# Order of transfers, three column slots and new places of the units in a stack of graph layers

**Trace summary.** How to read it: one execution, slowest core, us unless ns; L and a number is a source line. 1 busy time by engine, 2 the same in 40 slices (tenths; PEclk the granted TensorE clock), 3 DMA queues, 4 the chain that set the end, 5 groups by cost and what they waited for, 6 DMA issues and landing times.

```text
span 2123.8 us, 26081 instructions
## 1 busy us (share of the span) xinstructions
PE 1923.7 (91%) x9544; PEld 766.9 (36%) x9544; DVE 1102.2 (52%) x1982; ACT 848.6 (40%) x1143; POOL 408.3 (19%) x1416
## 2 busy tenths in 40 slices
PE   3767999979999799997999899997999979999998
PEld 2332333323433243333433334432344323333332
DVE  5667544664456544565445654465544654446302
ACT  4772455125552155512554235532355224551000
POOL 1451122111220122200222012211122111221000
PEclk6898999989999899998999999998999989999999
DMA  5993588967889488893888948898488966887100
GB/s 151 277 292 100 178 277 272 350 210 228 278 277 360 145 272 273 266 396 114 290 275 286 372 130 277 277 312 321 158 272 280 333 245 203 274 284 313 46 1 10
DMA packets 387376, 513.74 MB, mean 242 GB/s; under 512 B 49330, under 2 KB 311474, under 8 KB 372914
## 3 DMA queue, kind: packets, MB, share of 16 engines
q1 hardware_dynamic: 383744, 511.76, 72.0%
q10 hardware_dynamic: 3506, 0.33, 0.1%
HBM read 390.40 MB, written 121.63 MB: 241 GB/s over the span
## 4 chain that ended last, share of the span: by engine, by line
PE 71%; DVE 11%; SPq 5%; DMA 5%; ACT 4%; issue 2%; ACTq 1%; POOL 0%; DVEq 0%; POOLq 0%
PE pacc L739 44%; PE kacc L680 11%; PE strip L651 8%; DVE nat L545 4%; DVE nat L552 4%; SPq L343 3%; PE logits L667 3%; ACT col L430 3%; DMA turned_adj<-col 2%; PE strip L710 2%; DMA nat<-in_adj 2%; PE pacc L717 2%; SPq L337 1%; PE pacc L689 1%; SPq L313 1%
## 5 line engine op out<-in xcount | busy, mean ns | idle before, releaser
L739 PE MATMUL pacc<-aT,stat 128*64 128x512 f32 x4096 | 942.2, 598 | 5.0 <-DVE stat L591 3.8
L545 DVE TENSOR_TENSOR nat<-nat,col 128x1024 f32<-128x1024 f32 x224 | 274.6, 1226 | 578.6 <-ACT col L430 577.5
L739 PEld LDWEIGHTS pacc<-aT,stat 128*64 128x64 f32 x4096 | 273.9, 137 | 532.1 <-issue 511.0
L430 ACT ACTIVATE col<-strip 128x1024 f32<-128x1024 f32 x224 | 229.4, 1024 | 508.8 <-PE strip L651 385.9
L651 PE MATMUL strip<-ident,col 128*128 128x128 f32 x2048 | 290.9, 287 | 105.0 <-ACT col L430 59.0
L651 PEld LDWEIGHTS strip<-ident,col 128*128 128x128 f32 x2048 | 228.8, 145 | 302.5 <-issue 187.6
L420 ACT ACTIVATE nat<-nat 128x1024 f32<-128x1024 f32 x256 | 269.1, 1051 | 161.4 <-DMA nat<-in_adj 107.5
L552 DVE SCALAR_TENSOR_TENSOR nat<-nat,logits 128x1024 f32<-128x1024 f32 x240 | 293.0, 1221 | 11.1 <-ACT logits L435 3.1
L367 POOL TENSOR_TENSOR tiny<-kdeg 128x1 f32<-128x1 f32 x128 | 24.9, 194 | 1375.4 <-DVE nat L552 1375.4
L680 PE MATMUL kacc<-nat,xs 128*64 128x512 f32 x1024 | 255.1, 623 | 5.9 <-POOL xs L383 5.9
L739 PE MATMUL pacc<-aT,hm 128*64 128x512 f32 x1024 | 248.3, 637 | 6.8 <-issue 6.8
(11 more groups left out here) (92 smaller groups left out, 1129.1 us busy)
## 6 DMA issues: line engine op xcount, KB each, us to landing
col<-in_adj SPq DMA_DIRECT2D x256, 512.0 KB, 6.4
nat<-in_adj SPq DMA_DIRECT2D x256, 512.0 KB, 7.1
turned_adj<-col SPq DMA_DIRECT2D x224, 512.0 KB, 7.6
aT<-turned_adj SPq DMA_DIRECT2D x56, 2048.0 KB, 16.4
xb<-in_x SPq DMA_DIRECT2D x8, 512.0 KB, 5.4
out<-xb SPq DMA_DIRECT2D x16, 256.0 KB, 9.7
aT<-in_L_gnn_U ACTq DMA_DIRECT2D x1, 128.0 KB, 5.7
aT<-in_L_gnn_Wm ACTq DMA_DIRECT2D x6, 16.0 KB
```

The lines of the kernel that those rows point to most:

```text
L430: nc.scalar.activation(to, strip[:, :], ACT.Copy).then_inc(turned_ready, 1)
L545: nc.vector.tensor_tensor(rows, rows, turned_rows, ALU.add).then_inc(sum_ready, 1)
L739: mm = nc.tensor.matmul(pacc[g][e * C:(e + 1) * C, :], rows[:, t, :], tiles_of(aT[:, t, g * PAIR:(g + 1) * PAIR], e), start=(first and t = ...
```

**Timings so far.**

| | before |
|---|---|
| median of 3 runs | 2126.42 us (2123.79 to 2127.65) |
| profiled execution, its time | 2125.68 us |
| its span | 2123.8 us |
| mean granted TensorE clock | 0.961 of full |
| TensorE busy with matmuls | 1923.7 us (91%) |
| VectorE, ScalarE, GpSimd busy | 1102.2, 848.6, 408.3 us |
| transfers | 513.74 MB, mean 242 GB/s |

**Reference program.**

```python
h = relu(layernorm(x))                       # before each layer
# layer 0
K = 0.5 * (adj + adj.T) * sigmoid(U @ U.T);  d = rsqrt(max(K.sum(-1), 1e-12))
x = x + w_scale * ((K * d[:, None] * d[None, :]) @ h)
# layer 1
x = x + ((adj + I) @ h) / (adj + I).sum(-1)
# layer 2: three convolutions, relu behind the first two
h = adj @ (h @ Wm.T) + h @ Ws.T + b
x = x + h
# layer 3
x = x + (adj / max(adj.sum(-1), 1)) @ h
```

**Patch.** The first two stores of turned half strips of a batch are issued right behind the last refill of the batch before, ahead of its output stores. The columns have three slots instead of two (five in the head), the loads ahead of a body are ordered anew, and one column's issue moves ahead of the last refill. The units stand behind other groups, so do some products (`kprod`), the norm of the next x and the rows of layer 0. The weights are loaded by SyncE between units 4 and 9 of the head and turned behind unit 9, and no longer by ScalarE first and behind unit 3; their scale is copied by ScalarE in place of VectorE. In the head the first half of x is normed ahead of the first unit.

```diff
-NAT, COL, TURNED = 6, 2, 2
+NAT, COL, TURNED = 6, 3, 2
...
     MEAN: [("fold", 0, 11), ("rows", 0, 12), ("norm", 0, 12), ("fold", 1, 15), ("rows", 1, 15), ("turn", 0, 15),
-           ("msg", 0, 15), ("self", 0, 15), ("norm", 1, 15), ("turn", 1, 19), ("msg", 1, 19), ("self", 1, 19)],
+           ("spare", 0, 15), ("msg", 0, 15), ("self", 0, 15), ("norm", 1, 15), ("turn", 1, 18), ("msg", 1, 19),
+           ("self", 1, 19)],
...
-UNIT_AT = [1, 4, 7, 9] + [20 + n * 43 // 27 for n in range(28)]
-KPROD_AT = {0: 15, 1: 15, 14: 65, 15: 67}
-XNORM_AT = (2, 5)
-K_ROWS_AT = ((68, 70), (68, 72))
+UNIT_AT = [1, 4, 7, 9, 17, 21, 23] + [25 + n // 2 * 3 + n % 2 for n in range(25)]
+KPROD_AT = {0: 15, 15: 68}
+
+SPARE = 1
+XNORM_AT = (1, 4)
+K_ROWS_AT = ((69, 70), (69, 72))
...
-    steps = []
+    steps = [("xnorm", 0, 0)]
     for u in range(UNITS):
         steps += [("turned", 0, u), ("sim", 0, u)]
-        if u in (1, 2):
-            steps.append(("xnorm", 0, u - 1))
-        if u == 3:
+        if u == 0:
+            steps.append(("xnorm", 0, 1))
+        if u == 9:
             steps.append(("weights",))
...
-    def early(k):
-        columns = [("col", k, u) for u in range(EARLY)]
-        rows = [("nat", k, u) for u in range(EARLY)]
-        return [columns[0], rows[0], columns[1]] + rows[1:], columns[2:]
+        if 4 <= u < 10:
+            order.append(("weight", 0, u - 4))
+
+    def before_fills(k):
+        return [("x", k), ("col", k, 0), ("nat", k, 0), ("col", k, 1), ("nat", k, 1), ("col", k, 2), ("nat", k, 2),
+                ("nat", k, 3)]
+
+    def behind_fills(k):
+        return [("store", k, 0), ("nat", k, 4), ("store", k, 1), ("col", k, 4), ("nat", k, 5)]
...
     for k in range(1, batches):
-        for u in range(EARLY, UNITS):
-            order += [("col", k, u), ("nat", k, u)]
-            order += [("store", k, v) for v in range(0 if u == EARLY else u - STORE_LAG, u - STORE_LAG + 1)]
-        order += [("store", k, u) for u in range(UNITS - STORE_LAG, UNITS)]
+        for u in range(5, UNITS):
+            order.append(("col", k, u))
+            if u + 1 < UNITS:
+                order.append(("nat", k, u + 1))
+            order.append(("store", k, u - 3))
+        order += [("store", k, u) for u in range(UNITS - 3, UNITS)]
...
         if k + 1 < batches:
-            now, later = early(k + 1)
-            order += [("x", k + 1)] + now + fills[:7] + later[:1] + fills[7:] + later[1:] + outs
+            order += before_fills(k + 1) + fills[:7] + [("col", k + 1, 3)] + fills[7:] + behind_fills(k + 1) + outs
...
-                        sp.wait_ge(strip_turned, n - COL + 1)
+                        sp.wait_ge(strip_turned, k * UNITS if u < COL else n - COL + 1)
...
+                elif name == "weight":
+                    i, w = move[2] // 2, (wm, ws)[move[2] % 2][move[2] // 2]
+                    j = move[2]
+                    if j == 0:
+                        sp.wait_ge(const_zeroed, 2)
+                        sp.dma_start(w1, w_scale).then_inc(weights_loaded, 16)
+                    sp.dma_start(wraw[0:C, j, 0:C], w).then_inc(weights_loaded, 16)
+                    sp.dma_start(wraw[C:2 * C, j, C:2 * C], w).then_inc(weights_loaded, 16)
+                    half_of = slice(j % 2 * C, (j % 2 + 1) * C)
+                    sp.dma_start(bcol[half_of, i:i + 1], bias[i]).then_inc(weights_loaded, 16)
...
             act.dma_start(uraw, U.rearrange("(t p) r -> p t r", p=P)).then_inc(u_loaded, 16)
-            act.wait_ge(const_zeroed, 2)
-            act.dma_start(w1, w_scale).then_inc(weights_loaded, 16)
-            for i in range(L):
-                for j, w in ((2 * i, wm[i]), (2 * i + 1, ws[i])):
-                    act.dma_start(wraw[0:C, j, 0:C], w).then_inc(weights_loaded, 16)
-                    act.dma_start(wraw[C:2 * C, j, C:2 * C], w).then_inc(weights_loaded, 16)
-                act.dma_start(bcol[0:C, i:i + 1], bias[i]).then_inc(weights_loaded, 16)
-                act.dma_start(bcol[C:2 * C, i:i + 1], bias[i]).then_inc(weights_loaded, 16)
```

More of the change, by code:

```diff
@@ L26 @@
 STORE_LAG = 2
-EARLY = 4
 MEAN, CONV0, CONV1, CONV2, MESSAGES = range(5)
@@ L79, in schedule @@
                 done = u - 1 - BODY_LAG
-                if done >= 0 and done % 2 == 0 and done // 2 not in KPROD_AT:
+                if done >= 0 and done % 2 == 0 and done // 2 not in (SPARE, *KPROD_AT):
                     behind[first + UNIT_AT[u]].append(("kprod", k, done // 2))
@@ L92, in schedule @@
                 q = p + 1 if name in ("msg", "self") else p
-                behind[first + GROUPS * p + at].append((name, b, q, g))
+                if name != "spare":
+                    behind[first + GROUPS * p + at].append((name, b, q, g))
+                elif k < batches:
+                    behind[first + GROUPS * p + at].append(("kprod", k, SPARE))
         if k < batches:
@@ L110, in transfers @@
         order += [("col", 0, u), ("nat", 0, u)]
-    def early(k):
-        columns = [("col", k, u) for u in range(EARLY)]
-        rows = [("nat", k, u) for u in range(EARLY)]
-        return [columns[0], rows[0], columns[1]] + rows[1:], columns[2:]
+        if 4 <= u < 10:
[5 more added lines that the diff above has]
+        return [("store", k, 0), ("nat", k, 4), ("store", k, 1), ("col", k, 4), ("nat", k, 5)]
     if batches > 1:
-        now, later = early(1)
-        order += [("x", 1)] + now + later
+        order += before_fills(1) + [("col", 1, 3)] + behind_fills(1)
     for k in range(1, batches):
-        for u in range(EARLY, UNITS):
-            order += [("col", k, u), ("nat", k, u)]
-            order += [("store", k, v) for v in range(0 if u == EARLY else u - STORE_LAG, u - STORE_LAG + 1)]
-        order += [("store", k, u) for u in range(UNITS - STORE_LAG, UNITS)]
+        for u in range(5, UNITS):
[4 more added lines that the diff above has]
+        order += [("store", k, u) for u in range(UNITS - 3, UNITS)]
         fills = [("fill", k, m) for m in range(8)]
@@ L180, in col_count @@
     def col_count(k, u):
-        if k == 0:
-            return u // HEAD_COL + 1
-        return UNITS // HEAD_COL + (k - 1) * (UNITS // COL) + u // COL + 1
+        s = col_slot(k, u)
+        ahead = 0 if k == 0 else len(range(s, UNITS, HEAD_COL)) + (k - 1) * len(range(s, UNITS, COL))
+        return ahead + u // (COL if k else HEAD_COL) + 1
     def store_count(k, u):
@@ L246, in graph_stack @@
         weights_copied = sem("weights_copied")
-        wcol_ready = sem("wcol_ready")
         x_loaded = sem("x_loaded")
@@ L412, in _ @@
                                          ACT.Copy).then_inc(weights_copied, 1)
+                    nc.scalar.activation(wcol[:, :], strip[:, PAIR - 1:PAIR], ACT.Copy, scale=0.5)\
+                        .then_inc(weights_copied, 1)
                 elif name == "turned":
@@ L515, in _ @@
                 name = step[0]
[L516 to L520, removed]
+                if name == "coef":
                     k = step[1]
@@ L560, in _ @@
                         dve.wait_ge(dh_ready, b * STRIPS + STRIPS)
-                        dve.wait_ge(wcol_ready, 1)
+                        dve.wait_ge(weights_copied, 2)
                         then(nc.vector.tensor_scalar(coef0[:, :], dcol[:, :], wcol[:, 0:1], None, ALU.mult))
@@ L615, in bank_free @@
                 else:
-                    pe.wait_ge(weights_copied, 1)
-                    pe.wait_ge(wcol_ready, 1)
+                    pe.wait_ge(weights_copied, 2)
             def pair_free(b, p, g):
```

**Effect.** The edit cost 5.1% of the run time.

The changed kernel takes 2236.84 us (median of 4 runs, 2229.66 to 2238.55), the kernel before 2127.03 us (4 runs, 2123.79 to 2128.45): ratio 1.0512, with a 95% interval of 1.0493 to 1.0531. It is 110 us slower.

A forecast was written before the change was run, and what follows sets the result against it. TensorE, 91% busy, was taken as the bound, so only its idle time could be won: 70 us at seven body starts plus 6 us in the head, 2126.4 - 76 = 2050 us, range 2024 to 2084.

The forecast's parts named there:

- the units' spacing: In the steady loop: the spacing of the units hardly changes their number per group, so nothing was counted for it.
- The start of a body: Seven body starts: late store 0 costs about 14 us each; sending it behind the refill wins 10 us, 70 us in all.
- The flight of the store: At a body's start: store 0, leaving near 688 us, takes 7 us to land and is there at 695.
- the second norm of x: At a body's start: it ends on VectorE at 699.3 us, and only then come unit 2's two passes.
- the 4 us assumed: At a body's start: 4 us given back, as unit 3's logits wait for unit 2's passes on VectorE.
- The head: Before the first body: moving the weights' detour (hole of 9.79 us) and ScalarE's nineteen small loads gives 6 us.
- The way to slower: In seven bodies: crowded transfers land stores late, 2 us more at some 28 units each, near 2150 us; slower 0.03.

**Why the prediction was wrong.**

**Main cause, shown.** The kernel was forecast 76 us faster, at 2050 us, and became 110 us slower (2236.84 against 2127.03 us). In the loop of transfers the change puts the store of unit u-3 behind the row load of unit u+1 on the one queue of SyncE. For every second unit that load waits until TensorE's product of two earlier units frees a row slot, and the store of a half strip that is already there waits with it; in one round of the trace the half strip was ready at 536.14 us, the store left at 543.10, right behind the load, and the copy that needed the buffer ran at 549.63, after 6.10 us of waiting. With two buffers of turned half strips this comes back all through a body: 147 of 161 stores left more than 3 us late, before none did. Copies waited 555 us for stores instead of 122. Exchanging just the two entries, the store ahead of the row load, and nothing else in the changed kernel, gave 2036.92 us: 200 us less, and faster than the kernel before. The new loop put alone into the kernel before, with its two column slots, made it 2326.97 us in one run; there the store, issued one unit later than in the old loop, stood behind the waits of column loads even longer (461 us) than behind those of row loads (255 us).

**The step that failed: what was left out of the sum.** The diff rewrites the steady loop of transfers: the store comes one unit later than before, and the row load ahead of it is that of one unit further on. The forecast has no term for that; all it says of the loop is that the units' spacing counts for nothing. It priced the first 33 us of each body and the head, and took the rest, where 28 of 32 units lie, to stay. The missing term is 27 us a body: a body grew from 255.7 to 273.1 us although its start became 9.6 us shorter, and 17.4 + 9.6 = 27.0. It could have been had from the diff: for each entry of the queue, what it waits for, and which entry behind it is due sooner. The store of u-3 frees the buffer that unit u-1 wants; the row load of u+1 waits for the product of units u-5 and u-4, which stands behind unit u-2, one unit before unit u-1. So the store gets its turn with a single unit left, and it takes some 6 to 8 us to land, while units of the kernel before followed each other at 3 to 8 us. In the old order the load of u stood ahead of the store of u-2 and waited for a product behind unit u-3, which was done by the time that unit u-2 was copied: its waits for products came to 89.6 us in the whole kernel, against 865.6 us.

**The start of a body: right in size, partly by luck.** The forecast said that the late first store costs 14 us a body, of which 10 come back. The start became 9.6 us shorter (32.6 to 23.0 us). The flight of the store was wrong: the forecast took 7 us, as where the store was issued after the refill had landed. Issued at 709.99, with the refill under way, it landed at 722.92 and released the copy at 723.02, 13.0 us later and 19.0 us into the body, where the forecast had it there 16 us in. That cost next to nothing, because the second norm of x on VectorE, which the forecast rightly let stand in the way, ended at 724.00, 19.9 us into the body, as before. TensorE gave back 4.5 us in three waits (1.33, 1.64 and 1.53 us), close to the 4 us assumed. Moving the first two stores alone in the kernel before gave 37 us, 5.6 us a body, with 26.4 us for the same stretch; in the changed kernel the store leaves 5.9 us into the body instead of 9.6, and the wait of 2.32 us for unit 2's column is gone. What each of the two gives of the last 3.4 us was not tried.

**The head: right in sign, too small.** The forecast was 6 us. The first matmul groups behind the head began at 153.52, 157.50 and 158.31 us in the three kernels with the new head, and at 166.47, 167.37 and 172.53 us in the three with the old one: 12 us between the means, 8 to 19 us from pair to pair. Which part of the head's changes gave it was not tried.

**The sum of the traces.** Between the two profiled executions the head gave 13.9 us (167.37 to 153.52), and the issue of the last refill stood 7.7 us later than before in the first body, 77.2 us later in the fifth; the span ended 104.1 us later.

**The way to slower was named, with the wrong mechanism.** The forecast gave a chance of 0.03 to a slower kernel, and as the way to it named stores that land late because closer units and three column slots crowd the transfers, with 2 us more at each of some 28 units in seven bodies, at 2150 us. That product is 392 us, not the 100 us that 2150 us stand for; these would be 0.5 us a unit. The runs show 27 us a body, about 1 us a unit. Late stores they were, but nothing was crowded: in the stretch from 470 to 640 us the changed kernel moved 223 GB/s with the DMA engines 70% busy, and with the two entries exchanged 282 GB/s at 90%. Nor was it the places: with the old ones put back the changed kernel still took 2228.92 us.

**What is left open.** With the two entries exchanged the kernel is 89 us faster than before, near the 76 us forecast: the terms that had a price were sound in the main, and the one without a price decided. With the store ahead of the row load a body takes 244.3 us, 11.4 less than before, of which 9.6 are the start. What the third column slot and the new places share of the other 2 us was not separated. Nor was the store put back by one unit with the row load left ahead of it, or issued from another engine.

**What to carry to other kernels.**

A queue that one engine issues is a program with waits: an entry that waits holds back every entry behind it, ready or not. When a diff changes the order of such a list, write down beside each entry what it waits for and who needs what stands behind it, for the steady loop first and the edges later; a loop that runs 27 times a batch outweighs an edge. Put entries whose data is ready and whose consumer is near, as stores that free a small pair of buffers, ahead of look-ahead loads that wait for a slot.

**What the runs showed of the hardware.**

- In six bodies of the changed kernel the first 512 KB store, issued 5.3 to 7.0 us behind a 2 MB refill, took 11.5 to 13.0 us to land, beside a median of 6.5 us for all its stores. Each time it landed 1.2 to 1.3 us after the refill; with just the first two stores early in the kernel before, issued 7.8 to 9.4 us behind the refill, it was 2.6 to 2.7 us after it in all six. So the landing went by the refill's and hardly by the store's own issue, and an issue earlier still would be expected to gain little; no run tried one. The issue itself took 0.46 us at 709.99.
- TensorE's busy time grew together with its waits: of the 104 us between the two profiled spans 69 are idle time of TensorE, and 35 are the same 9544 matmuls taking longer. The granted clock was 0.96 instead of 1.00 from 470 to 640 us, but over the whole span it hardly differs (0.958 and 0.961); how much of the 35 us it explains was not measured.
- Three executions with the same head ended it at 153.52, 157.50 and 158.31 us. Up to 153 us the first had a granted clock of 0.87, the other two of 0.83, and TensorE was busy 92.0, 98.0 and 98.8 us with the same 496 matmuls. So a gain of 4 us in the head is not to be read from one trace.
